# High parts between two graph layers written by ScalarE in place of VectorE, with a new order of the middle turns

### What does this kernel compute?

```python
def reference(x, adj, ...):
    # block 0: q, k, v = x @ W + b; scores = q k^T / sqrt(32) + beta * adj, masked where adj <= 0
    #          softmax, out = probs @ v
    x = _layernorm(x + _L0_gnn_ref(x, adj, ...))
    # block 1, for l in range(2):
    #   m_left, m_right = h @ W_left[l].T, h @ W_right[l].T
    #   u = (h m_left^T) * triu(adj) + (h m_right^T) * triu(adj, 1)^T, over sqrt(384)
    #   a = exp(u) * adj;  attention = a / (sum(a) + 1e-10)
    #   h = relu(layer_norm(attention @ (h @ W_lin[l].T + b_lin[l])) * a + b)
    x = _layernorm(x + _L1_gnn_ref(x, adj, ...))
    return x
```

### What was edited?

The cast that DVE made from `x_pr` to `hT_hi` in unit W is gone. ACT reads the transposes' bank twice in its unit W: once into `hT_hi`, once into `x_pr`, with the same activation. The two waits that guard `hT_hi` move along. DVE still makes `hT_lo`. The same unit W serves the opening; the closing's half units (`w`) are as they were. The order of the units in the middle lists of all engines is new, that of the transfers too; the opening and closing lists are unchanged. No other code changes.

```diff
@@ -140,32 +140,32 @@
     return [
         (0, ("K", 0)), (-1, ("N", 1, 0)), (-1, ("N", 1, 1)), (0, ("T", 0)), (-1, ("N", 1, 2)), (0, ("T", 1)),
         (-1, ("N", 1, 3)), (0, ("T", 2)), (0, ("T", 3)), (-1, ("N", 1, 4)), (0, ("K", 1)), (0, ("V", 0)),
-        (-1, ("N", 1, 5)), (-1, ("H", 1, 0)), (0, ("T", 4)), (0, ("O", 0)), (0, ("T", 5)), (-1, ("U", 1, 0)),
-        (0, ("T", 6)), (0, ("T", 7)), (-1, ("H", 1, 1)), (0, ("K", 2)), (0, ("V", 1)), (-1, ("H", 1, 2)),
-        (-1, ("U", 1, 1)), (0, ("T", 8)), (0, ("O", 1)), (0, ("T", 9)), (1, ("A", 0)), (0, ("T", 10)),
-        (0, ("T", 11)), (-1, ("H", 1, 3)), (0, ("V", 2)), (-1, ("C", 1, 0)), (0, ("O", 2)), (1, ("A", 1)),
-        (-1, ("C", 1, 1)), (1, ("A", 2)), (-1, ("C", 1, 2)), (-1, ("C", 1, 3)), (0, ("D", 0)), (0, ("D", 1)),
+        (-1, ("N", 1, 5)), (0, ("T", 4)), (-1, ("H", 1, 0)), (0, ("O", 0)), (0, ("T", 5)), (-1, ("U", 1, 0)),
+        (0, ("T", 6)), (0, ("T", 7)), (-1, ("H", 1, 1)), (0, ("K", 2)), (0, ("V", 1)), (-1, ("U", 1, 1)),
+        (0, ("T", 8)), (-1, ("H", 1, 2)), (0, ("O", 1)), (1, ("A", 0)), (0, ("T", 9)), (0, ("T", 10)),
+        (0, ("T", 11)), (-1, ("H", 1, 3)), (0, ("V", 2)), (-1, ("C", 1, 0)), (0, ("O", 2)), (-1, ("C", 1, 1)),
+        (1, ("A", 1)), (-1, ("C", 1, 2)), (1, ("A", 2)), (-1, ("C", 1, 3)), (0, ("D", 0)), (0, ("D", 1)),
         (0, ("D", 2)), (1, ("A", 3)), (0, ("N", 0, 0)), (0, ("N", 0, 1)), (0, ("N", 0, 2)), (0, ("N", 0, 3)),
-        (0, ("N", 0, 4)), (0, ("N", 0, 5)), (1, ("B", 0)), (0, ("H", 0, 0)), (0, ("U", 0, 0)), (0, ("H", 0, 1)),
-        (0, ("H", 0, 2)), (0, ("H", 0, 3)), (0, ("U", 0, 1)), (0, ("C", 0, 0)), (0, ("C", 0, 1)), (1, ("B", 1)),
-        (0, ("C", 0, 2)), (0, ("C", 0, 3)), (1, ("B", 2)), (1, ("A", 4)), (1, ("B", 3)), (0, ("W", 0)),
-        (0, ("W", 1)), (0, ("W", 2)), (1, ("A", 5)),
+        (0, ("N", 0, 4)), (0, ("N", 0, 5)), (0, ("H", 0, 0)), (0, ("U", 0, 0)), (0, ("H", 0, 1)), (0, ("H", 0, 2)),
+        (0, ("U", 0, 1)), (0, ("H", 0, 3)), (1, ("B", 0)), (0, ("C", 0, 0)), (0, ("C", 0, 1)), (0, ("C", 0, 2)),
+        (0, ("C", 0, 3)), (1, ("B", 1)), (1, ("B", 2)), (1, ("A", 4)), (0, ("W", 0)), (0, ("W", 1)), (0, ("W", 2)),
+        (1, ("B", 3)), (1, ("A", 5)),
     ]
 
 
 def middle_scalar():
 
     return [
-        (1, ("P", 0)), (-1, ("N", 1, 0)), (0, ("Q", 0)), (0, ("Q", 1)), (-1, ("N", 1, 1)), (0, ("Q", 2)),
-        (-1, ("N", 1, 2)), (0, ("T", 0)), (0, ("Q", 3)), (0, ("T", 1)), (0, ("T", 2)), (-1, ("N", 1, 3)),
-        (0, ("T", 3)), (-1, ("N", 1, 4)), (0, ("O", 0)), (0, ("Q", 4)), (1, ("P", 1)), (-1, ("N", 1, 5)),
-        (0, ("Q", 5)), (0, ("Q", 6)), (0, ("T", 4)), (0, ("Q", 7)), (0, ("T", 5)), (0, ("T", 6)), (0, ("T", 7)),
-        (1, ("P", 2)), (0, ("Q", 8)), (0, ("O", 1)), (-1, ("E", 1, 0)), (0, ("Q", 9)), (0, ("T", 8)),
-        (0, ("Q", 10)), (0, ("Q", 11)), (0, ("T", 9)), (0, ("T", 10)), (0, ("T", 11)), (-1, ("E", 1, 1)),
-        (0, ("O", 2)), (1, ("A", 0)), (1, ("A", 1)), (-1, ("C", 1, 0)), (-1, ("C", 1, 1)), (-1, ("C", 1, 2)),
-        (-1, ("C", 1, 3)), (0, ("D", 0)), (0, ("D", 1)), (0, ("D", 2)), (0, ("N", 0, 0)), (0, ("N", 0, 1)),
-        (0, ("N", 0, 2)), (0, ("N", 0, 3)), (0, ("N", 0, 4)), (0, ("N", 0, 5)), (1, ("A", 2)), (0, ("E", 0, 0)),
-        (0, ("E", 0, 1)), (0, ("C", 0, 0)), (0, ("C", 0, 1)), (0, ("C", 0, 2)), (0, ("C", 0, 3)), (1, ("A", 3)),
+        (-1, ("N", 1, 0)), (0, ("Q", 0)), (0, ("Q", 1)), (-1, ("N", 1, 1)), (0, ("Q", 2)), (0, ("T", 0)),
+        (-1, ("N", 1, 2)), (0, ("Q", 3)), (0, ("T", 1)), (0, ("T", 2)), (-1, ("N", 1, 3)), (0, ("T", 3)),
+        (1, ("P", 0)), (-1, ("N", 1, 4)), (1, ("P", 1)), (1, ("P", 2)), (0, ("Q", 4)), (0, ("O", 0)),
+        (-1, ("N", 1, 5)), (0, ("Q", 5)), (0, ("Q", 6)), (0, ("T", 4)), (0, ("Q", 7)), (0, ("T", 5)), (0, ("T", 6)),
+        (0, ("T", 7)), (0, ("Q", 8)), (0, ("O", 1)), (0, ("Q", 9)), (0, ("T", 8)), (0, ("Q", 10)), (0, ("Q", 11)),
+        (-1, ("E", 1, 0)), (0, ("T", 9)), (0, ("T", 10)), (0, ("T", 11)), (0, ("O", 2)), (1, ("A", 0)),
+        (-1, ("E", 1, 1)), (-1, ("C", 1, 0)), (-1, ("C", 1, 1)), (-1, ("C", 1, 2)), (1, ("A", 1)),
+        (-1, ("C", 1, 3)), (0, ("D", 0)), (0, ("D", 1)), (1, ("A", 2)), (0, ("D", 2)), (0, ("N", 0, 0)),
+        (0, ("N", 0, 1)), (0, ("N", 0, 2)), (0, ("N", 0, 3)), (0, ("N", 0, 4)), (1, ("A", 3)), (0, ("N", 0, 5)),
+        (0, ("E", 0, 0)), (0, ("E", 0, 1)), (0, ("C", 0, 0)), (0, ("C", 0, 1)), (0, ("C", 0, 2)), (0, ("C", 0, 3)),
         (0, ("W", 0)), (0, ("W", 1)), (1, ("A", 4)), (0, ("W", 2)), (1, ("A", 5)),
     ]
 
@@ -174,30 +174,30 @@
 
     return [
         (0, ("S", 0)), (0, ("S", 1)), (-1, ("N", 1, 0)), (0, ("S", 2)), (0, ("Q", 0)), (-1, ("N", 1, 1)),
-        (0, ("S", 3)), (-1, ("N", 1, 2)), (0, ("Q", 1)), (0, ("Q", 2)), (0, ("Q", 3)), (-1, ("N", 1, 3)),
+        (0, ("S", 3)), (-1, ("N", 1, 2)), (0, ("Q", 1)), (-1, ("N", 1, 3)), (0, ("Q", 2)), (0, ("Q", 3)),
         (-1, ("N", 1, 4)), (0, ("S", 4)), (0, ("S", 5)), (0, ("S", 6)), (0, ("Q", 4)), (-1, ("N", 1, 5)),
-        (0, ("S", 7)), (-1, ("H", 1, 0)), (0, ("O", 0)), (0, ("Q", 5)), (-1, ("M", 1, 0)), (0, ("Q", 6)),
-        (0, ("Q", 7)), (-1, ("H", 1, 1)), (0, ("S", 8)), (0, ("S", 9)), (0, ("S", 10)), (0, ("Q", 8)),
-        (-1, ("E", 1, 0)), (0, ("S", 11)), (0, ("O", 1)), (-1, ("M", 1, 1)), (0, ("Q", 9)), (-1, ("H", 1, 2)),
-        (-1, ("H", 1, 3)), (0, ("Q", 10)), (0, ("Q", 11)), (-1, ("E", 1, 1)), (0, ("O", 2)), (0, ("X", 0)),
-        (-1, ("C", 1, 0)), (-1, ("C", 1, 1)), (0, ("X", 1)), (-1, ("C", 1, 2)), (-1, ("C", 1, 3)), (-1, ("F", 0)),
+        (0, ("S", 7)), (0, ("O", 0)), (0, ("Q", 5)), (-1, ("M", 1, 0)), (0, ("Q", 6)), (0, ("Q", 7)),
+        (-1, ("H", 1, 0)), (-1, ("H", 1, 1)), (0, ("S", 8)), (0, ("S", 9)), (0, ("S", 10)), (0, ("Q", 8)),
+        (0, ("S", 11)), (0, ("O", 1)), (0, ("Q", 9)), (-1, ("H", 1, 2)), (-1, ("E", 1, 0)), (0, ("Q", 10)),
+        (-1, ("H", 1, 3)), (0, ("Q", 11)), (-1, ("M", 1, 1)), (0, ("O", 2)), (-1, ("E", 1, 1)), (0, ("X", 0)),
+        (-1, ("C", 1, 0)), (0, ("X", 1)), (-1, ("C", 1, 1)), (-1, ("C", 1, 2)), (-1, ("C", 1, 3)), (-1, ("F", 0)),
         (0, ("D", 0)), (0, ("D", 1)), (0, ("D", 2)), (-1, ("F", 1)), (-1, ("F", 2)), (0, ("N", 0, 0)),
         (-1, ("F", 3)), (0, ("N", 0, 1)), (-1, ("F", 4)), (0, ("N", 0, 2)), (-1, ("F", 5)), (0, ("N", 0, 3)),
-        (-1, ("F", 6)), (0, ("N", 0, 4)), (-1, ("F", 7)), (0, ("N", 0, 5)), (-1, ("F", 8)), (1, ("B", 0)),
-        (-1, ("F", 9)), (0, ("H", 0, 0)), (-1, ("F", 10)), (0, ("M", 0, 0)), (0, ("H", 0, 1)), (-1, ("F", 11)),
-        (0, ("H", 0, 2)), (0, ("H", 0, 3)), (0, ("E", 0, 0)), (0, ("M", 0, 1)), (0, ("E", 0, 1)), (0, ("C", 0, 0)),
-        (1, ("B", 1)), (0, ("C", 0, 1)), (0, ("C", 0, 2)), (0, ("C", 0, 3)), (0, ("Y", 0)), (1, ("A", 5)),
-        (0, ("Y", 1)), (0, ("Y", 2)), (0, ("Y", 3)), (0, ("Y", 4)), (0, ("Y", 5)), (1, ("B", 2)), (1, ("B", 3)),
-        (0, ("W", 0)), (0, ("W", 1)), (0, ("W", 2)),
+        (-1, ("F", 6)), (0, ("N", 0, 4)), (-1, ("F", 7)), (0, ("N", 0, 5)), (-1, ("F", 8)), (0, ("H", 0, 0)),
+        (-1, ("F", 9)), (-1, ("F", 10)), (0, ("M", 0, 0)), (-1, ("F", 11)), (0, ("H", 0, 1)), (0, ("M", 0, 1)),
+        (0, ("H", 0, 2)), (0, ("H", 0, 3)), (0, ("E", 0, 0)), (1, ("B", 0)), (0, ("E", 0, 1)), (0, ("C", 0, 0)),
+        (0, ("C", 0, 1)), (0, ("C", 0, 2)), (0, ("C", 0, 3)), (0, ("Y", 0)), (0, ("Y", 1)), (0, ("Y", 2)),
+        (0, ("Y", 3)), (0, ("Y", 4)), (0, ("Y", 5)), (1, ("B", 1)), (1, ("B", 2)), (0, ("W", 0)), (1, ("B", 3)),
+        (0, ("W", 1)), (1, ("A", 5)), (0, ("W", 2)),
     ]
 
 
 def middle_others():
 
     return [
-        (0, ("O", 0)), (1, ("I", "xT")), (1, ("P", 0)), (0, ("I", "xn")), (1, ("P", 1)), (0, ("I", "adjT")),
-        (-1, ("I", "x1")), (0, ("I", "keep")), (1, ("P", 2)), (0, ("O", 1)), (0, ("O", 2)), (0, ("X", 0)),
-        (0, ("R", 0)), (-1, ("F", 0)), (-1, ("F", 10)), (0, ("Y", 0)), (1, ("I", "adj")), (-1, ("I", "store")),
+        (0, ("O", 0)), (1, ("I", "xT")), (0, ("I", "xn")), (-1, ("I", "x1")), (1, ("P", 0)), (1, ("P", 1)),
+        (0, ("I", "adjT")), (1, ("P", 2)), (0, ("O", 1)), (0, ("O", 2)), (0, ("X", 0)), (-1, ("I", "store")),
+        (-1, ("F", 0)), (0, ("R", 0)), (-1, ("F", 10)), (0, ("I", "keep")), (1, ("I", "adj")), (0, ("Y", 0)),
     ]
 
 
@@ -829,6 +829,10 @@
                     eng.wait_ge(rsum_ok, 2 * NQ if isinstance(h, int) and h == 0 else (h + 1) * NQ)
                     if some(n := h * GB):
                         eng.wait_ge(res1_ok, n)
+                    eng.wait_ge(hl_mm, h * (L * GB) + GB)
+                    eng.wait_ge(u_mm, h * (2 * L) + 2)
+                    eng.activation(hT_hi[:, c, :], w_banks[c][:, :], ACT.Relu, bias=lnb_c[:, c:c + 1],
+                                   scale=lna_c[:, c:c + 1]).then_inc(h1_hi_ok, 1)
                     eng.activation(x_pr[:, c, :], w_banks[c][:, :], ACT.Relu, bias=lnb_c[:, c:c + 1],
                                    scale=lna_c[:, c:c + 1]).then_inc(h1_ok, 1)
 
@@ -1123,9 +1127,6 @@
```

(3 more changed lines are left out.)

### What did one profiled run look like?

How to read it: one execution, slowest core, us unless ns; L and a number is a source line. 1 busy time by engine, 2 the same in 40 slices (tenths; PEclk the granted TensorE clock), 3 DMA queues, 4 the chain that set the end, 5 groups by cost and what they waited for, 6 DMA issues and landing times.

```text
span 1463.5 us, 29936 instructions
## 1 busy us (share of the span) xinstructions
PE 1419.7 (97%) x10252; PEld 1208.6 (83%) x10252; DVE 1216.1 (83%) x2651; ACT 698.3 (48%) x1654; POOL 228.9 (16%) x208
## 2 busy tenths in 40 slices
PE   7999999999999999999999999999999999999896
PEld 6787887888888888888888888888888888878785
DVE  6796788887888888888888888878888887888886
ACT  5573264462734527264362644627355272643621
POOL 3221012020110301103021110301103011020110
PEclk9999999999999999999999999999999999999998
DMA  6110211101111110211101111101111102111000
GB/s 210 55 39 22 79 45 59 65 29 50 43 57 64 57 44 20 68 54 57 64 28 50 43 57 64 47 32 43 57 64 57 64 0 79 43 57 43 30 23 22
DMA packets 27396, 76.50 MB, mean 52 GB/s; under 512 B 2784, under 2 KB 15072, under 8 KB 27360
## 3 DMA queue, kind: packets, MB, share of 16 engines
q1 hardware_dynamic: 27360, 76.04, 14.9%
HBM read 51.65 MB, written 24.38 MB: 52 GB/s over the span
## 4 chain that ended last, share of the span: by engine, by line
PE 88%; DVE 6%; POOL 3%; issue 2%; ACT 1%; DMA 0%; SPq 0%; POOLq 0%; DVEq 0%; ACTq 0%
PE bank_n L1216 44%; PE bank_s L1216 14%; PE bank_u L1455 9%; PE bank_s L1361 6%; PE bank_s L1354 4%; PE bank_n L1465 3%; PE bank_o L1374 3%; DVE xn L1061 2%; PE bank_o L1382 1%; POOL xn L670 1%; POOL rs L677 1%; DVE st L1137 1%; PE bank_s L1394 1%; DVE oT L1043 1%; DVE mv L1054 1%
## 5 line engine op out<-in xcount | busy, mean ns | idle before, releaser
L774 ACT ACTIVATE pr<-pr,nmax 128x128 f32<-128x128 f32 x768 | 240.5, 392 | 61.7 <-DVE nmax L1028 59.9
L1216 PE MATMUL bank_n<-hT_hi,w_hi 128*128 128x512 f32 (+1 forms) x576 | 232.5, 404 | 2.5 <-DVE hT_lo L1130 1.4
L1216 PE MATMUL bank_n<-hT_hi,w_lo 128*128 128x512 f32 (+1 forms) x576 | 224.7, 390 | 0.0
L1216 PE MATMUL bank_n<-hT_lo,w_hi 128*128 128x512 f32 (+1 forms) x576 | 224.1, 389 | 0.0
L804 ACT ACTIVATE nT_hi<-bank_n 128x512 fp32r<-128x512 f32 x180 | 107.3, 596 | 183.5 <-PE bank_n L1216 183.0
L1072 DVE TENSOR_TENSOR nT_lo<-bank_n,nT_hi 128x512 fp32r<-128x512 f32 x180 | 124.0, 689 | 80.6 <-ACT nT_hi L804 80.5
L670 POOL TENSOR_TENSOR xn<-xn,oT 128x512 f32<-128x512 f32 x48 | 61.8, 1289 | 594.8 <-DVE oT L1043 594.8
L1023 DVE SCALAR_TENSOR_TENSOR pr<-bank_s,bias 128x512 f32<-128x512 f32 x192 | 131.4, 684 | 16.8 <-PE bank_s L1354 7.5
L1028 DVE TENSOR_REDUCE nmax<-pr 128x4 f32<-128x512 f32 x192 | 131.8, 686 | 6.6
L1216 PEld LDWEIGHTS bank_n<-hT_hi,w_hi 128*128 128x128 f32 x576 | 108.8, 189 | 30.4 <-issue 4.7
L1216 PE MATMUL bank_n<-w_hi,hT_hi 128*128 128x384 f32 x372 | 130.0, 349 | 0.0
(11 more groups left out here) (195 smaller groups left out, 3172.8 us busy)
## 6 DMA issues: line engine op xcount, KB each, us to landing
xn<-xn_in SPq DMA_DIRECT2D x16, 768.0 KB, 5.7
cs<-xT_in SPq DMA_DIRECT2D x15, 768.0 KB, 4.4
out_dram<-xn SPq DMA_DIRECT2D x15, 768.0 KB, 3.6
pr<-out_dram SPq DMA_DIRECT2D x15, 768.0 KB, 5.2
out_dram<-cs SPq DMA_DIRECT2D x15, 768.0 KB, 3.9
adj<-adj_in SPq DMA_DIRECT2D x16, 256.0 KB, 3.6
adjT<-adjT_in SPq DMA_DIRECT2D x16, 256.0 KB, 2.7
hl<-wl_in SPq DMA_DIRECT2D x2, 576.0 KB, 4.6
```

What stands on the lines that cost most here:

```text
L774: last = eng.activation(pr[:, q % 3, b, :], pr[:, q % 3, b, :], ACT.Exp, bias=nmax[:, q % 3, b:b + 1])
L1216: last = eng.matmul(out, a(c), b(c), start=(c == 0 and n == 0), stop=(c == DC - 1 and n == 2))
```

### How long did it take before?

| what | before |
|---|---|
| time, median of 3 runs (lowest to highest) | 1466.99 us (1465.68 to 1467.59) |
| profiled execution: its time, its span | 1465.2 us, 1463.5 us |
| mean granted TensorE clock | 0.994 of full |
| PE busy | 1419.7 us, 97% |
| DVE busy | 1216.1 us, 83% |
| ACT busy | 698.3 us, 48% |
| POOL busy | 228.9 us, 16% |
| mean DMA rate | 52 GB/s |
| chain of waits: share of PE, DVE, POOL | 88%, 6%, 3% |
| DVE cast of a high part between the layers (L1128), median | 0.422 us, x39 in the stretch 200 to 1344 us |
| DVE remainder after it (L1130), median | 0.693 us |

### What was predicted before the run?

The prediction took TensorE to set the time. A loss of 1.3 us over 13 turns at T4 and T8 plus 0.3 us for the opening made about 1.6 us, giving 1468.5 us, range 1462 to 1476.

### Did it help?

Run time stayed within half a per cent, up by 0.42%.

| | before | after |
|---|---|---|
| time, median of 6 runs each (lowest to highest) | 1465.76 us (1464.64 to 1467.59) | 1472.12 us (1471.39 to 1473.26) |
| ratio after / before | | 1.0042, 95% interval 1.0029 to 1.0055 |
| span of the profiled execution | 1463.5 us | 1469.7 us |

A forecast was written before the change was run, and what follows sets the result against it.

The forecast's parts named there:

- DVE's relief is worth nothing on the path: Loop turn: three casts of 0.42 us leave DVE, 83% busy, but PE waits for neither DVE nor ACT around W.
- a few tenths in the first block: First block, where layer 2 follows W directly: ACT's added passes lengthen the chain before it by a few tenths.
- lose their cover: Loop: with H moved after T4 and T8, cover falls to 3.1 and 3.2 us; 0 to 0.3 us a turn together.
- DVE perhaps still at the last remainder: At T4 and T8: possible DVE lateness, counted with handovers in the 0 to 0.3 us a turn.
- The change leaves the gap at the norm chain: Before the x1 transposes (L1394): the idle 0.5 us a turn stays, PE work behind the last attention transpose being only reordered.
- the way to the other side: Norm chain starts or ends earlier against its cover; L1394 gap closes wholly, 6.5 us, 1460.5 us; faster by over 0.2%: 0.19.
- opening 0.3: Opening: a loss of 0.3 us, added to the loop's loss.
- T4 and T8 1.3: Loop: the likeliest 0.1 us a turn at the two places together, 1.3 us over 13 turns.
- The forecast's likeliest case: Whole kernel: time within 0.2% of before, chance 0.47; slower by over 0.2% had 0.34.

### Why was the prediction near, and what it had wrong?

**The main cause.** The change made the kernel 6.4 us slower (1465.76 to 1472.12 us), in two nearly equal halves. About 3.2 us are lost at the opening's two units W (transposes of the normed rows, once for each of the first two groups), because ACT reads each transposes' bank twice: with only the opening's casts given back to DVE the kernel took 1468.91 us. About 3.2 us are lost in the loop by the new order of the units: with the order alone, and DVE's cast everywhere, it took 1468.77 us where before took 1465.62. The two do not just add, though. The double read with the old order took 1483.39 us, 17.8 us over before: the new order is what hides it in the loop, since PE then needs 5.08 us from W to K0 (the next scores) with the double read and without. Most likely the B product that now stands behind W does this; it was not moved alone.

**PE sets the time, and DVE's relief is worth nothing on the path.** Right. With DVE's casts back, the turn under the new order stayed at 88.77 us, against 88.76 us.

**Three ACT passes of about 0.60 us are worth nothing around W, and a few tenths in the first block.** This step failed. I took the price from plain copies. A read with a scale and a bias for each partition took 0.78 us, 0.66 us apart, and the old row for the same activation would have said so. And I looked only at the chain to the remainder, not at when the bank is free and what else stands in ACT's queue. At the opening's first W, the next product N needs the bank that ACT reads last. Before, this bank was free after three reads, and N started 0.31 us later, behind DVE's first remainder; now it waits for six reads: +1.20 us, and +0.8 us because the granted clock stayed at 0.50 for longer. At the second W, ACT's copy of q/k stood behind four reads and held K0 by 0.64 us, and the last read held the N behind it by 0.24 us: 0.86 us for the stretch to the third W. Together 2.9 us, not a few tenths. And around W in the loop it is worth nothing only with the new order; with the old one it cost 1.12 us in each turn.

**T4 and T8 (transposes of the exponentials) lose their cover, 0 to 0.3 us in a turn, 0.1 likeliest.** Half right. T4 never waited. T8 waited 0.37 us, and the piece from K2 (the last scores) to V2 (the last weighted values) grew by 0.26 us, 3.4 us over 13 turns; with PE's old order put back there it fell to 11.99 us again. The shorter cover alone did not do it: DVE came to the score unit S8 0.77 us after K2. I had that as "DVE perhaps still at the last remainder" and named the wrong work. 0.74 of the 0.77 us are one sum for the graph layer's weights (`uc<-uw`), which took 1.17 us where it took 0.43, while POOL ran its subtractions for xT_lo: the new order makes the two meet. Without these 0.74 us S8 would start as K2 ends, and T8 would be ready before U is done; this is an estimate from the starts in the trace, and no run tested it alone.

**Four C products in a row, which the prediction left out.** They use two banks in turn, so the third and fourth wait for ACT to copy out the first and second: 0.34 us in a turn, 4.4 us over the loop. With a B put back between the pairs this piece lost exactly that, while a new wait at an H product cost 1.50 us.

**The change leaves the gap at the norm chain.** Wrong, and it hid part of the loss: the piece from V2 to the transposes of x1 fell by 0.42 us, 5.5 us over the loop, and idle time before these transposes from 6.5 to 1.6 us. I gave this as the way to the other side, because DVE has less to do. The reason was another: with DVE's casts back and the new order the piece stayed at 9.70 us. DVE's four norm instructions for x1 do not even start sooner (7.83 us after V2, against 7.64), but they took 2.27 us together and now take 1.65. Before, POOL built its triangle masks (two selects, 769.19 to 770.53 us) while DVE ran the four (769.26 to 771.53 us); the two that met a select took 0.78 us each, the other two 0.47. The new POOL order puts the masks after the next square root (779.11 us), and all four take 0.47 us. The rows agree in every run: 2.3 us in the old order with ACT's double read, 1.65 us with the new order and DVE's cast. That it is POOL that slows them was read from this overlap and not tested by itself.

**The sum.** I had 1.6 us of loss, and 1468.5 us from a median of 1466.99 us for before. The loss was 6.4 us, and over all its runs before took 1465.76 us, so the time came 3.6 us higher, inside the range of 1462 to 1476 us. Two terms were undersized (opening 0.3 for 3.2 us, T4 and T8 1.3 for 3.4 us), one was missing (+4.4 us at the C products), and one gain was missing (-5.5 us). The last two nearly cancelled, and that they did was luck; so was the high first median, which hid 1.2 us of the miss. The forecast's likeliest case, no change beyond 0.2%, was not the outcome.

### What carries over to other kernels?

An extra reader of a PSUM bank costs where the bank is needed next, and everything behind it in the reader's queue comes later; count reads until the bank is free, at the price of the same form of instruction. Where PE is full, compare the starts of the same products piece by piece: a wait of 0.3 us hardly shows in the busy and idle columns, but starts repeat within 0.05 us from turn to turn. Compare also the duration of the same instruction before and after: here a new order made some instructions of DVE faster and others slower, by which work of POOL they met. A unit in a tuned order often covers two waits, so moving it back cures one and opens the other; check what each neighbour's bank and the queue of the engine that empties it need before you move it.

### What did the runs show of the hardware?

Some DVE instructions took longer when they met one of POOL. Four fp32 instructions of 384 elements, SBUF to SBUF, cost 2.27 us together while POOL ran two selects of 0.64 and 0.75 us (0.78 us each for two of them, 0.47 us for the others), and 1.65 us without. The view of before by stretches over just those four:

```profile
769.26:771.53 2.27, 1.82 (x6) 0.63 (x5) 2.27 (x5) 0.98 (x2) 1.27 (x2) 1.00 0.00 0
```

A DVE sum of 256 elements with two inputs in SBUF (`uc<-uw`) took 0.43 us alone and 1.17 us when a POOL subtraction had started 0.42 us ahead of it; that subtraction ended 0.28 us before it did. Where the DVE instruction had started first, by 0.10 us, it took its 0.43 us, and the POOL subtraction took 1.47 us in place of 1.27 to 1.30. DVE's reductions of 512 elements, with one input, took 0.68 us beside the same POOL work as elsewhere.

The Trainium skill, "SBUF — State Buffer", section "SBUF: two separate sides", says that DVE and GpSimd share one pair of ports under an exclusive lock, that whichever starts first keeps it for the whole instruction, and that DVE needs it in a two-port mode or, against a GpSimd instruction that reads SBUF, with two SBUF inputs. The trace agrees for the sum with two inputs (1.17 us, and 1.47 us for POOL the other way round). The four norm instructions have one tile as input, and no run here shows in which mode DVE worked.

The grant of TensorE's clock after a short idle stretch differs between executions that do the same work there. In the opening it was at 0.50 until about 121 us before and until about 124 us after. In all four traces with ACT's double read in the opening it was low for about twice as long as before. Of the three other traces with DVE's cast there, one had it low for as long as before and two not at all. PE's work ahead of it does not tell these apart. The kernel with the new order alone, and then the one with the opening's cast and two parts of the order put back, from 118 us on:

```profile
118.00:120.00 2.00, 0.64 (x5) 0.40 (x3) 1.93 (x4) 1.39 (x2) 0.55 (x1) 1.00 0.28 58
120.00:122.00 2.00, 2.00 (x6) 1.29 (x5) 1.65 (x3) 0.00 (x0) 0.00 (x0) 0.54 0.83 320
```

```profile
118.00:120.00 2.00, 0.64 (x5) 0.38 (x4) 1.93 (x4) 1.31 (x2) 0.47 (x1) 1.00 0.31 55
120.00:122.00 2.00, 1.86 (x8) 0.91 (x7) 1.57 (x3) 0.00 (x0) 0.00 (x0) 1.00 0.84 329
```

Both have 0.64 us of PE work in the first stretch, and the grant fell in one alone. What decides it stays open. Matmuls of 512 columns started 0.43 us apart at 0.50 and 0.23 us apart at 1.00.
